# The transposed adjacency in two tiles on a second DMA queue, with the q and k weights as extra columns

## What was changed

`small` loses the four q and k weights; the host lays them as columns 256 and 257 behind each tile of the transposed adjacency. That array is loaded in two tiles (128 partitions x 258) on ScalarE's queue, ahead of `small`, into a buffer of its own of which `inv_sum` now uses the first 512 columns. ScalarE copies the high part of one tile and rounds one normed tile, then does the same for the second. VectorE makes the low part per tile, in a new order. GpSimd no longer makes the low part of the two columns. The warm-up has 32 transposes instead of 34.

```diff
@@ -53,11 +53,10 @@
         adj_off = sb("adj_off", [P, CT, C])
         adj_t_hi = sb("adj_t_hi", [P, CT, C + 2], F32R)
         adj_t_lo = sb("adj_t_lo", [P, CT, C + 2], F32R)
-        small = sb("small", [P, 3 * CT + 2])
-        wqk = small[:, 0:2 * CT].rearrange("p (t s) -> p t s", t=CT)
-        bm_col = small[:, 2 * CT:3 * CT]
-        gate = small[:, 3 * CT:3 * CT + 1]
-        sigma = small[:, 3 * CT + 1:3 * CT + 2]
+        small = sb("small", [P, CT + 2])
+        bm_col = small[:, 0:CT]
+        gate = small[:, CT:CT + 1]
+        sigma = small[:, CT + 1:CT + 2]
         mix = sb("mix", [P, 4])
         neg_rate = sb("neg_rate", [P, 1])
         w_hi = sb("w_hi", [P, 2, DT, D], F32R)
@@ -92,7 +91,8 @@
         att_lo = sb("att_lo", [P, DT, D], F32R)
         att_sum = sb("att_sum", [P, D])
         inv_cols = sb("inv_cols", [P, DT])
-        inv_sum = sb("inv_sum", [P, D])
+        first_raw = sb("first_raw", [P, CT * (C + 2)])
+        inv_sum = first_raw[:, 0:D]
         msg = sb("msg", [P, CT, D])
         stats2 = sb("stats2", [P, CT, 6])
         mv2 = sb("mv2", [P, CT, 2])
@@ -123,8 +123,8 @@
 
         raw = [y_gram[:, part].rearrange("p k t c -> p k (t c)") for part in range(2)]
         raw += [lang_grav[:, :, :, :].rearrange("p a t c -> p a (t c)"), x2[:, 1]]
-        pair_sum = inv_sum[:, :]
-        adj_t_raw = inv_sum[:, :].rearrange("p (t c) -> p t c", t=CT)
+        pair_sum = inv_sum
+        adj_t_raw = first_raw[:, :].rearrange("p (t c) -> p t c", t=CT)
 
         wv_hi = z_hi[:, :, :, :].rearrange("p a (t s) c -> p (a t) (s c)", s=2)
         wv_lo = z_lo[:, :, :, :].rearrange("p a (t s) c -> p (a t) (s c)", s=2)
@@ -136,7 +136,7 @@
         adj_loaded = sem("adj_loaded")
         small_loaded = sem("small_loaded")
         w_loaded = [sems(f"w_loaded_{k}", 2) for k in range(2)]
-        adj_t_loaded = sem("adj_t_loaded")
+        adj_t_loaded = sems("adj_t_loaded", CT)
         fold_loaded = sems("fold_loaded", DT)
         adj_hi_made = sem("adj_hi_made")
         adj_lo_made = sem("adj_lo_made")
@@ -249,7 +249,7 @@
         FOLD_EARLY, FOLD_LATE = (1, 3, 2), 0
         FOLD_ORDER = (1, 0, 3, 2)
         POOL_FOLDS = (3,)
-        WARM_UP = 34
+        WARM_UP = 32
 
         def which(t):
 
@@ -329,7 +329,6 @@
 
             sp.dma_start(xs[:, 0, 0], x[0, :, 0]).then_inc(x_head_loaded, 16)
             sp.dma_start(xs[:, 0, 1], x[0, :, 1]).then_inc(x_loaded[0], 16)
-            sp.dma_start(adj_t_raw, adj_t).then_inc(adj_t_loaded, 16)
             for d in range(DT):
                 sp.dma_start(raw[d], w_fold[d]).then_inc(fold_loaded[d], 16)
             sp.dma_start(xs[:, 1], x[1]).then_inc(x_loaded[1], 16)
@@ -393,9 +392,6 @@
                 pool.wait_ge(mean1_negated, count)
                 nc.gpsimd.tensor_tensor(shift1[:], shift1[:], rstd1[:], ALU.mult).then_inc(shift1_made, 1)
 
-            pool.wait_ge(adj_hi_made, 1)
-            nc.gpsimd.tensor_tensor(adj_t_lo[:, :, C:C + 2], wqk, adj_t_hi[:, :, C:C + 2].bitcast(F32),
-                                    ALU.subtract).then_inc(adj_lo_made, 1)
             for ct in range(CT):
                 col = slice(ct, ct + 1)
                 pool.wait_ge(first_mv_made, ct + 1)
@@ -452,6 +448,8 @@
 
         @block.scalar
         def _(act):
+            for ct in range(CT):
+                act.dma_start(adj_t_raw[:, ct], adj_t[:, ct]).then_inc(adj_t_loaded[ct], 16)
             act.dma_start(small[:], small_in).then_inc(small_loaded, 16)
 
             def first_norm(n, row_tiles=range(CT)):
@@ -481,11 +479,10 @@
 
             act.wait_ge(consts_made, 2)
             nc.scalar.activation(att_c[:], minus_half[:], ACT.Exp)
-            act.wait_ge(small_loaded, 16)
-            nc.scalar.activation(adj_t_hi[:, :, C:C + 2], wqk, ACT.Copy).then_inc(adj_hi_made, 1)
-            act.wait_ge(adj_t_loaded, 16)
-            nc.scalar.activation(adj_t_hi[:, :, 0:C], adj_t_raw, ACT.Copy).then_inc(adj_hi_made, 1)
-            first_norm(0)
+            for ct in range(CT):
+                act.wait_ge(adj_t_loaded[ct], 16)
+                nc.scalar.activation(adj_t_hi[:, ct, :], adj_t_raw[:, ct], ACT.Copy).then_inc(adj_hi_made, 1)
+                first_norm(0, (ct,))
             for d in range(2):
                 fold_high(d)
 
@@ -604,6 +601,7 @@
                     attention_high(0)
                     attention_high(1)
                 if t == 0:
+                    act.wait_ge(small_loaded, 16)
                     nc.scalar.activation(gate, gate, ACT.Exp, scale=-1.0).then_inc(exp_made, 1)
                     nc.scalar.activation(sigma, sigma, ACT.Exp).then_inc(exp_made, 1)
                     weight_high(0, 0)
@@ -611,7 +609,7 @@
                 def inverse_rows():
 
                     act.wait_ge(inv_rows_ready, a_count)
-                    nc.scalar.activation(inv_sum[:], bank[:, 3, :], ACT.Copy).then_inc(inv_sum_made, 1)
+                    nc.scalar.activation(inv_sum, bank[:, 3, :], ACT.Copy).then_inc(inv_sum_made, 1)
 
                 if has_b:
                     z_high(1, 1)
@@ -699,23 +697,41 @@
                 dve.wait_ge(first_stats_made, ct + 1)
                 nc.vector.bn_aggr(mv1[:, ct, :], stats1[:, ct, :]).then_inc(first_mv_made, 1)
 
-            for ct in range(CT):
+            def first_shift(ct):
+
                 col = slice(ct, ct + 1)
                 dve.wait_ge(first_rstd_made, ct + 1)
                 nc.vector.scalar_tensor_tensor(out=shift1[:, col], in0=mv1[:, ct, 0:1], scalar=-1.0, in1=rstd1[:, col],
                                                op0=ALU.mult, op1=ALU.mult).then_inc(first_shift_made, 1)
+
+            def first_scale(ct):
+
+                col = slice(ct, ct + 1)
                 dve.wait_ge(first_shift_made, ct + 1)
                 nc.vector.tensor_scalar(normed[:, ct, :], xs[:, 0, ct, :], rstd1[:, col], shift1[:, col],
                                         ALU.mult, ALU.add).then_inc(first_scaled, 1)
-                if ct == 0:
-                    dve.wait_ge(adj_hi_made, 2)
-                    low_part(adj_t_lo[:, :, 0:C], adj_t_raw, adj_t_hi[:, :, 0:C], adj_lo_made)
-            for ct in range(CT):
+
+            def adj_low(ct):
+
+                dve.wait_ge(adj_hi_made, ct + 1)
+                low_part(adj_t_lo[:, ct, :], adj_t_raw[:, ct], adj_t_hi[:, ct, :], adj_lo_made)
+
+            def first_low(ct):
+
                 dve.wait_ge(first_scaled, ct + 1)
                 dve.wait_ge(h1_hi_made[ct], 1)
                 nc.vector.scalar_tensor_tensor(out=h1_lo[:, ct, :], in0=normed[:, ct, :], scalar=0.0,
                                                in1=h1_hi[:, ct, :].bitcast(F32),
                                                op0=ALU.max, op1=ALU.subtract).then_inc(h1_split, 1)
+
+            first_shift(0)
+            first_scale(0)
+            adj_low(0)
+            first_shift(1)
+            first_low(0)
+            first_scale(1)
+            adj_low(1)
+            first_low(1)
             fold_low(0)
 
             def scalars():
@@ -850,7 +866,7 @@
 
                 def scale_messages(ct):
                     dve.wait_ge(msg_ready[ct], a_count)
-                    nc.vector.tensor_tensor(msg[:, ct, :], bank[:, message_bank(a, ct), :], inv_sum[:],
+                    nc.vector.tensor_tensor(msg[:, ct, :], bank[:, message_bank(a, ct), :], inv_sum,
                                             ALU.mult).then_inc(msg_scaled[ct], 1)
 
                 def attention_low(h):
@@ -1165,7 +1181,7 @@
                 def first_features():
 
                     for c, lhs, rhs, made, count in ((0, h1_hi, adj_t_hi, h1_hi_made[0], 1),
-                                                     (0, h1_hi, adj_t_lo, adj_lo_made, 2),
+                                                     (0, h1_hi, adj_t_lo, adj_lo_made, 1),
                                                      (0, h1_lo, adj_t_hi, h1_split, 1),
                                                      (1, h1_hi, adj_t_hi, h1_hi_made[1], 1),
                                                      (1, h1_hi, adj_t_lo, adj_lo_made, 2),
@@ -1410,8 +1426,8 @@
         return _np.reshape(v, (-1, P)).T
 
     scalars = [_np.broadcast_to(_np.reshape(v, (1, 1)), (P, 1)) for v in (L1_gnn_gate_logit, L1_gnn_log_sigma)]
-    wqk = _np.reshape(_np.stack([column_tiles(L0_gnn_wq), column_tiles(L0_gnn_wk)], axis=-1), (P, -1))
-    small = _np.concatenate([wqk, column_tiles(L0_gnn_bm)] + scalars, axis=1)
+    wqk = _np.stack([column_tiles(L0_gnn_wq), column_tiles(L0_gnn_wk)], axis=-1)
+    small = _np.concatenate([column_tiles(L0_gnn_bm)] + scalars, axis=1)
 
 
     def row_tiles(a):
@@ -1423,7 +1439,8 @@
 
     shares = _np.split(row_tiles(x), CORES)
     fold_tiles = _np.stack([row_tiles(L1_gnn_W_V), row_tiles(_np.asarray(L1_gnn_W_O).T)])
-    repeated = [row_tiles(adj), row_tiles(_np.asarray(adj).T), small, halves(L1_gnn_W_lang), halves(L1_gnn_W_grav),
```

(2 more changed lines are left out.)

## What the kernel has to compute

```
h = relu(layernorm(x))                       # x: 32 x 256 x 512, adj: 256 x 256
q = wq . h ; k = wk . h                      # 512 values each
scores = leaky_relu(q[None, :] + k[:, None])
att = softmax(scores, axis=-1)
x = x + relu(adj @ (h @ att.T) + bm)
h = relu(layernorm(x))
K = gate * rows(relu(cos(h W_lang.T))) + (1 - gate) * rows(exp(-d2(h W_grav.T) / (2 sigma^2)))
x = x + (K @ (h W_V.T)) @ W_O.T              # K causal, without its diagonal
```

## Where the time went without the edit

| what | value |
| --- | --- |
| time, median of 3 runs | 178.69 us (177.78 to 194.06) |
| the profiled execution: its time | 178.21 us |
| the profiled execution: span of its slowest core | 176.5 us (cores: 174.6 to 176.5) |
| busy share of the span: PE, VectorE, ScalarE, GpSimd | 94%, 77%, 49%, 13% |
| granted TensorE clock | 1.000 on seven cores, 0.999 on the slowest |
| chain that ended last: PE, VectorE, DMA, ScalarE | 79%, 10%, 3%, 2% |

### Its profile

The page is one execution under the profiler, slowest core; times in us unless marked ns, Lnnn a source line. Parts: engine busy times, 40 slices in busy tenths (PEclk is TensorE's granted clock), DMA queues, the critical chain, the costliest instruction groups (busy, mean ns, idle before and its releaser), DMA issues.

```text
span 176.5 us, 2872 instructions; the slowest of 8 cores (174.6 to 176.5 us)
## 1 busy us (share of the span) xinstructions
PE 166.8 (94%) x1100; PEld 149.3 (85%) x1100; DVE 136.1 (77%) x328; ACT 85.7 (49%) x148; POOL 22.4 (13%) x46
## 2 busy tenths in 40 slices
PE   6799989889999999999999999998999999999990
PEld 6787868689978989999889889996799899997780
DVE  0799979989997895897898849966839896338981
ACT  3487717595973513466925143555064344432310
POOL 1405053210050130002000400000001300002000
PEclk9999999999999999999999999999999999999999
DMA  6898460300000020000011000000020000000033
GB/s 126 274 315 265 137 188 9 119 0 6 0 0 0 23 99 0 0 4 0 0 62 62 0 0 0 4 0 0 9 113 0 0 0 6 0 0 2 0 119 123
DMA packets 3326, 9.11 MB, mean 52 GB/s; under 512 B 496, under 2 KB 752, under 8 KB 3312
## 3 DMA queue, kind: packets, MB, share of 16 engines
q1 hardware_dynamic: 3168, 8.91, 15.7%
q10 hardware_dynamic: 144, 0.00, 0.0%
HBM read 6.82 MB, written 2.10 MB: 51 GB/s over the span
## 4 chain that ended last, share of the span: by engine, by line
PE 79%; DVE 10%; DMA 3%; ACT 2%; issue 1%; POOL 1%; SPq 0%; POOLq 0%
PE bank L242 20%; PE bank L244 19%; PE bank L243 19%; PE bank L1018 8%; PE bank L1136 4%; PE bank L1137 4%; DMA inv_sum<-in_adj_t 3%; PE bank L1154 2%; PE bank L1175 2%; DVE att L870 2%; DVE att_lo L237 1%; ACT h_hi L465 1%; ACT normed L465 1%; DVE z_lo L237 1%; DVE ht_lo L237 1%
## 5 line engine op out<-in xcount | busy, mean ns | idle before, releaser
L242 PE MATMUL bank<-ht_hi,w_lo 128*128 128x256 f32 x128 | 36.7, 287 | 0.6 <-DVE ht_lo L767 0.6
L244 PE MATMUL bank<-ht_hi,w_hi 128*128 128x256 f32 x128 | 36.0, 282 | 0.0
L243 PE MATMUL bank<-ht_lo,w_hi 128*128 128x256 f32 x128 | 36.0, 281 | 0.0
L242 PEld LDWEIGHTS bank<-ht_hi,w_lo 128*128 128x128 f32 x128 | 24.1, 188 | 0.9 <-issue 0.8
L243 PEld LDWEIGHTS bank<-ht_lo,w_hi 128*128 128x128 f32 x128 | 24.1, 189 | 0.1
L244 PEld LDWEIGHTS bank<-ht_hi,w_hi 128*128 128x128 f32 x128 | 24.1, 188 | 0.0
L237 DVE TENSOR_TENSOR z_lo<-bank,z_hi 128x512 fp32r<-128x512 f32 x16 | 10.9, 684 | 8.1 <-ACT z_hi L525 8.1
L1137 PE MATMUL bank<-z_half,z_hi 128*128 128x256 f32 x64 | 15.5, 283 | 0.0
L1136 PE MATMUL bank<-z_hi,z_lo 128*128 128x256 f32 x64 | 15.5, 283 | 0.0
L242 PE MATMUL bank<-wvo_hi,ht_lo 128*128 128x512 f32 x32 | 13.5, 422 | 0.0
L525 ACT ACTIVATE z_hi<-bank 128x512 fp32r<-128x512 f32 x16 | 9.4, 589 | 8.2 <-PE bank L244 8.2
(11 more groups left out here) (179 smaller groups left out, 422.0 us busy)
## 6 DMA issues: line engine op xcount, KB each, us to landing
xs<-in_x SPq DMA_DIRECT2D x3, 512.0 KB, 3.7
y_gram<-in_w_fold SPq DMA_DIRECT2D x2, 512.0 KB, 7.4
y_gram<-in_w_lang_t SPq DMA_DIRECT2D x2, 512.0 KB, 4.9
out_x<-x SPq DMA_DIRECT2D x2, 512.0 KB, 2.8
out_x<-x SPq DMA_DIRECT2D x3, 256.0 KB, 3.7
xs<-in_x SPq DMA_DIRECT2D x2, 256.0 KB, 4.1
lang_grav<-in_w_fold SPq DMA_DIRECT2D x1, 512.0 KB, 9.5
x<-in_w_fold SPq DMA_DIRECT2D x1, 512.0 KB, 10.5
```

The source lines that it names most:

```text
L242: nc.tensor.matmul(dst, lhs_lo, rhs_hi, start=(begins and n == 0), stop=False)
L243: nc.tensor.matmul(dst, lhs_hi, rhs_lo, start=False, stop=False)
L244: last = nc.tensor.matmul(dst, lhs_hi, rhs_hi, start=False, stop=(ends and n == len(pairs) - 1))
```

## A guess before measuring

TensorE's matmul stream fills most of the 176.5 us span; the change touches the first 12 us. At best 0.95 us gained, 0.5 lost to x's delay, part given back at the fold: 178.2 less 0.3 gives 177.9 us, range 176.9 to 179.2.

## Timing with the edit

Slower: a run takes 0.83% more time than it did.

| what | before | after |
| --- | --- | --- |
| time, median of 5 runs | 178.50 us (177.78 to 194.06) | 179.75 us (179.12 to 195.89) |
| ratio to before | | 1.0083, 95% interval 1.0045 to 1.0121 |
| profiled execution: its time | 178.21 us | 179.12 us |
| profiled execution: spans of cores 0 to 7 | 174.6, 175.6, 176.2, 175.0, 176.0, 176.5, 176.4, 174.8 us | 176.6, 176.1, 175.1, 177.3, 176.9, 175.1, 177.3, 175.2 us |

One of the five executions on each side, the 194 and 196 us ones, was disturbed on one die and is left out of the ratio. The change made the kernel slower by 0.8%, outside what its measurement leaves open.

The account below looks back on a forecast made before the run.

Parts of the forecast that it names:

- The wait on the adjacency's copy: Start of the first features: ScalarE's first rounding could begin at about 6.75 instead of 7.70 us, 0.95 us at best.
- What the second queue costs x: Loads at the start: 128 KB of adjacency sharing the DMA engines delays the first x tile by up to 0.6 us; 0.5 counted.
- the strongest way to be wrong: Second queue holds up both x tiles by more than a microsecond, second half of the features starts late: 179.2 us.
- The second x tile's delay hides: Second x tile may come 1.2 us later, but its matmuls started only after 10 us, so this stays about hidden.
- The gain is partly given back at the fold tile: ScalarE's second pair of fold copies, at 12.66 us ahead of the exponentials, partly gives back the earlier start; 0.3 us left.
- The base: Unchanged kernel's time, about 178.2 us, from close earlier executions of 177.78, 178.69 and the profiled 178.21 us.

## Looking back

### Why the prediction was wrong

**The wait on the adjacency's copy (right).** The prediction said that the first features (the product of the normed x and the transposed adjacency) waited for a copy that followed the adjacency's transfer, and that the change takes this wait away, for 0.95 us at best. It does: with everything of the change but the second queue, the features started at 7.57 us on average over the cores instead of 8.58.

**What the second queue costs x (the step that failed).** The prediction sized the first x tile's delay by bytes: 128 KB more on the same engines, at most 0.6 us and 0.5 us in the sum, for every core alike. Measured were 1.3 us on average, and very unequal: 2.4, 2.6 and 3.4 us on cores 0, 3 and 4, and 0.2 to 1.1 us on the rest. **This is the main cause of the outcome: with the adjacency issued on ScalarE's queue beside x on SyncE's, x no longer comes first, and on one core of each neighbouring pair its first tile, its second or both come late.** With the queue alone moved, the kernel took 1.0146 times the time of before [1.0069, 1.0223]; with the queue alone put back into the whole change, 1.0017 [0.9969, 1.0065] instead of 1.0083. The Trainium skill's "DMA: Bandwidth & Descriptors" (Issuing engines are not separate DMA queues) says that transfers issued by several engines run on the same 16 DMA engines and interleave. The traces agree: on core 3 x and the adjacency arrive together, at 7.25 and 7.45 us, where before x came first, at 4.64 us, and the adjacency at 6.75. With it goes an uneven split: from 2 to 6 us one core of each neighbouring pair takes 59 to 69% of what the pair moves (51 to 58% with one queue, at about the same sum). Why a pair splits unevenly, and how much of x's delay is due to the split and how much to the lost order, is not shown; a difference in when the two cores begin was not looked into, and neither was another second queue than ScalarE's.

**One core for eight.** The prediction reckoned on the slowest core's rows of before and put one delay on it. The time is the largest of eight spans. Cores 2 and 5 gained 1.1 and 1.4 us of span and counted for nothing; cores 0 and 3 lost 2.0 and 2.3 us. The latest start of attention moved from 15.04 to 15.80 us, and the largest span from 176.5 to 177.3 us. The prediction did name this side (both x tiles held up by more than a microsecond) as the strongest way to be wrong, at 179.2 us, the upper end of its range; it took 177.9 us as its forecast, and the time was 179.75 us, beyond both.

**The second x tile's delay hides (missed).** The prediction counted only the second tile's matmuls, which started after 10 us. It overlooked that VectorE takes the second tile's statistics ahead of the first tile's shift. On core 6 the first tile was there at 4.00 us, the second at 7.33, and the first shift came at 8.16 us (5.70 before). This alone used up what the earlier copy of the adjacency gave: the features started at 9.19 us, before at 9.23.

**The gain is partly given back at the fold tile (right in kind, too small).** The prediction held that ScalarE's copies of the third fold tile, ahead of the exponentials on which attention waits, give part of the earlier start back, and left 0.3 us of gain. More than all was given back. With the adjacency on SyncE's queue and the rest of the change kept, the features started 1.0 us earlier and attention 0.6 us later than before (14.70 against 14.10 us on average), as ScalarE waited for that tile on seven cores instead of one. Part of this is that the two tiles of the adjacency take two issues on SyncE, which issued the fold tile at 3.58 instead of 3.11 us. With ScalarE's exponentials moved ahead of that tile's copies as well, attention opened at 13.92 us, but 0.5 of the 0.8 us was lost again behind it, and the ratio to before, 0.9979 [0.9954, 1.0004], is not clear of 1. In the changed kernel itself this wait is what core 6, one of its two slowest, lost: the fold tile was there at 14.50 instead of 13.74 us, and attention opened 0.8 us later although the features had not moved.

**The clock was left out.** The profiled execution of the changed kernel kept a full clock throughout, so its 0.8 us more of span owe nothing to it. But in the four executions that the ratio rests on, 3 of 32 cores have a mean clock of 0.987, with spans of 177.8 to 179.7 us; the other 29 average 176.1 us. In two of the four the slowest core is one of these, at 178.0 and 179.7 us, where the slowest core with a full clock took 177.1 and 177.5 us. In the later executions of the kernel before, 11 of 288 core spans come with a mean clock of 0.990 or less. With the queue alone moved, on the four cores that started their features at 10.6 us or later, the clock fell to half for a little over 3 us and cost them 0.6 to 1.4 us. That part of the change's loss comes so is likely and was not shown apart: a warm-up of 44 instead of 34 transposes, tried for it, left TensorE idle for 1.8 to 2.7 us on the cores whose clock fell all the same.

**The base.** The 178.2 us taken for an unchanged kernel were low: the median beside the changed kernel was 178.5 us, and later executions of the kernel before had medians of 178.6 and 179.1 us.

### What to carry to other kernels

When the start waits for several loads and the DMA engines are busy, try them in one queue first, in the order in which they are needed. Here a second queue did not raise what a pair of cores moved in all (395 to 451 GB/s, before 417 to 450); it brought the adjacency's first tile sooner on most cores and x later on all, and made neighbours unequal. Read the start of every core, not of the slowest alone: the time follows the latest core, so that a change that takes a microsecond from two cores and adds two to two others is a loss. And before an earlier start is counted as a gain, follow the in-order engines to the next transfer they wait for.

### What the hardware did that was not expected

- With one queue, neighbouring cores split their first transfers 51 to 58% to the rest (16 pairs, four kernels); with two queues 59 to 69% (16 pairs, four kernels). In every one of those last 16 pairs, the core that got more could begin the second x tile's statistics before its neighbour. The sum of a pair stayed at 395 to 457 GB/s. Each core's stretch is counted from its own first instruction.
- Of 64 profiled cores, the clock fell between 10 and 20 us on 10. All 10 were among the 13 that started their features at 10.1 us or later; none of the 51 that started by 9.9 us. The idle time just before was 3.56 us on one that fell and 1.79 us on another, and 3.42 us on one that kept its clock, so its length alone does not tell them apart. From the features to the start of attention, a core whose clock fell took 0.6 to 1.6 us longer than most cores of its run that kept theirs.
